# Graph network kernel: two own row slots and a ring per side for the edge chunks, low rows on GpSimd

**Profiler page.** How to read it: one execution, slowest core, us unless ns; L and a number is a source line. 1 busy time by engine, 2 the same in 40 slices (tenths; PEclk the granted TensorE clock), 3 DMA queues, 4 the chain that set the end, 5 groups by cost and what they waited for, 6 DMA issues and landing times.

```text
span 1760.5 us, 46492 instructions
## 1 busy us (share of the span) xinstructions
PE 1555.5 (88%) x13011; PEld 1203.9 (68%) x13012; DVE 923.0 (52%) x3136; ACT 804.4 (46%) x2168; POOL 199.2 (11%) x736
## 2 busy tenths in 40 slices
PE   0677889989888988888866999999999999999997
PEld 0423456656565665666445888888888888888886
DVE  3556789878788887887664222222222222222433
ACT  0357779878788887887654111111111111111000
POOL 1422222222111111111033000000000000000000
PEclk9999999999999999999788999999999999999999
DMA  2000000000000000000013000000000000002002
GB/s 95 1 1 1 1 2 0 1 1 0 1 1 1 1 1 1 1 1 1 1 52 119 22 21 21 19 21 21 21 21 19 19 21 21 21 18 99 22 25 77
DMA packets 29895, 34.85 MB, mean 20 GB/s; under 512 B 2648, under 2 KB 28741, under 8 KB 29672
## 3 DMA queue, kind: packets, MB, share of 16 engines
q1 hardware_dynamic: 29800, 33.88, 5.9%
HBM read 24.12 MB, written 9.75 MB: 19 GB/s over the span
## 4 chain that ended last, share of the span: by engine, by line
PE 77%; DVE 8%; issue 6%; ACT 3%; DVEq 2%; DMA 1%; POOLq 1%; SPq 1%; POOL 0%; ACTq 0%
PE ps L975 40%; PE ps L910 10%; PE ps L400 6%; PE ps L884 5%; PE ps L887 5%; PE ps L890 5%; PE ps L900 4%; PE ps L389 2%; DVE lo_rows L696 1%; DVEq L247 1%; DVE h L710 1%; DMA wgt_raw<-in_edge_weight 1%; DVE key_rows L698 1%; ACT lo_rows L462 1%; ACT wadj L474 1%
## 5 line engine op out<-in xcount | busy, mean ns | idle before, releaser
L975 PE MATMUL ps<-z,adj 128*128 128x256 f16 x6250 | 731.3, 273 | 3.4 <-DVE z L800 2.1
L975 PEld LDWEIGHTS ps<-z,adj 128*128 (+1 forms) x6250 | 609.6, 98 | 90.0 <-issue 4.8
L462 ACT ACTIVATE lo_rows<-lo_rows,scal 128x128 f16<-128x128 f16 x666 | 239.8, 400 | 81.1 <-DVE lo_rows L696 81.0
L884 PE MATMUL ps<-key_rows,lo_rows 128*128 128x400 f16 x666 | 235.0, 353 | 27.3 <-DVE key_rows L698 24.9
L910 PE MATMUL ps<-y,wadjT 128*128 (+1 forms) x1875 | 242.8, 277 | 4.3 <-ACT wadjT L486 2.3
L887 PE MATMUL ps<-key_rows,lo_rows 128*128 128x400 f16 x666 | 235.7, 354 | 2.6 <-ACT lo_rows L462 2.0
L890 PE MATMUL ps<-key_rows,lo_rows 128*128 128x400 f16 x666 | 235.9, 354 | 1.9 <-DVE lo_rows L702 1.0
L696 DVE TENSOR_SCALAR lo_rows<-iota_lo,scal 128x128 f16<-128x128 f16 x666 | 165.7, 249 | 109.7 <-issue 55.5
L910 PEld LDWEIGHTS ps<-y,wadjT 128*128 128x128 f16 x1875 | 182.1, 99 | 53.8 <-ACT wadjT L486 8.9
L363 POOL TENSOR_TENSOR scal<-tab,win_key 128x4 f32 (+1 forms) x666 | 144.9, 219 | 651.2 <-ACT lo_rows L462 273.6
L710 DVE TENSOR_TENSOR h<-ps,h 128x512 f32<-128x512 f32 (+1 forms) x325 | 203.6, 661 | 16.1 <-PE ps L910 15.8
(11 more groups left out here) (117 smaller groups left out, 1111.0 us busy)
## 6 DMA issues: line engine op xcount, KB each, us to landing
base_ring<-base_scratch SPq DMA_DIRECT2D x125, 128.0 KB, 2.0
x_scratch<-h SPq DMA_DIRECT2D x5, 640.0 KB, 2.9
base_scratch<-base_ring SPq DMA_DIRECT2D x25, 128.0 KB, 1.7
h<-x_scratch SPq DMA_DIRECT2D x1, 3200.0 KB, 11.3
h<-in_x SPq DMA_DIRECT2D x1, 3072.0 KB
result<-h SPq DMA_DIRECT2D x4, 640.0 KB
result<-h SPq DMA_DIRECT2D x1, 512.0 KB
w<-in_L_gnn_W SPq DMA_DIRECT2D x1, 256.0 KB, 10.7
```

The source lines that it names most:

```text
L462: nc.scalar.activation(rows[:, q, 1, :], rows[:, q, 0, :], ACT.Copy, scale=scal[:, s, q, 2:3]).then_inc(wh_made[s][q], 1)
L884: nc.tensor.matmul(ps[:, CNT + side, 0:NB * WIN], lo_rows[s][:, q, 0, :], keys, start=False, stop=True, skip_group_check=True)
L975: last = nc.tensor.matmul(ps[:, AGG + j, 0:width], adj[:, it * G + j, b, :], z[:, (1 - parity) * NB + b, half * D:half * D + width], start ...
```

**Old kernel.**

| | us |
|---|---|
| median of 3 runs (lowest, highest) | 1760.75 (1756.28, 1765.07) |
| profiled execution: its own time, its span | 1762.26, 1760.5 |
| TensorE matmul busy in the span | 1555.5 (88%) |
| VectorE, ScalarE, GpSimd busy | 923.0, 804.4, 199.2 |

**Reference program.**

```python
def layernorm(v):                       # per row, eps 1e-5
    return (v - mean(v)) / sqrt(var(v) + 1e-5)

h  = segment_sum(edge_weight[:, None] * x[src], dst) @ W0.T + b0
x1 = layernorm(x + h)
o = x1
for _ in range(5):
    agg = segment_sum(o[src], dst) / maximum(degree(dst), 1)[:, None]
    o = relu((0.1 * x1 + 0.9 * agg) @ W1)
return layernorm(x1 + o)
```

**Patch.** A window's first two chunks get slots of their side, one lane each, and every further chunk, one at a time, one of two ring slots of the same side; a window's count of chunks is no longer rounded up to an even one, only to at least two. The scalar tiles are gone: VectorE, ScalarE and GpSimd take a chunk's scalars from the table itself with a register as index, and the window's base is added in the key's instruction. For that VectorE and ScalarE, too, load the first chunks of the windows (16 registers a block). The low weight rows are made on GpSimd, all of them. TensorE no longer clears the banks with one-column matmuls; the first chunk's products start them, and all three rows are awaited ahead of a chunk's three matmuls.

```diff
-    Q = 2
-    FURTHER = 2
-    WL_DVE = 1
+    FIRST, RING = 2, 2
+    SLOTS = FIRST + RING
...
     def load_block(eng, regs, d, chunks=False):
         eng.reg_mov(regs[0], regs[WPB])
+        eng.reg_mov(regs[1], regs[WPB + 1])
         n = 2 if chunks else 1
-        eng.load(regs[1:1 + n * WPB], bounds[0:1, bass.ds(d, 1), 0:n, :].rearrange("o d m w -> o (d m w)"))
+        eng.load(regs[2:2 + n * WPB], bounds[0:1, bass.ds(d, 1), 0:n, :].rearrange("o d m w -> o (d m w)"))
...
     def all_steps(eng, pair, side, window, one_step):
-        one_step(side, eng.snap(pair + 1), eng.snap(pair + 2), None)
-        with eng.If(window[0] < window[1]):
-            with eng.Fori(window[0], window[1]) as step:
-                one_step(FURTHER, eng.snap(step + 1), eng.snap(step + 2), step)
+        start_, end, chunk0 = window
+        for q in range(FIRST):
+            one_step(q, q, eng.snap(pair + 1), eng.snap(pair + 2),
+                     None if chunk0 is None else eng.snap((chunk0 + q).with_bounds(min_val=0, max_val=NCHP - 1)))
+        shift = None if chunk0 is None else eng.snap(chunk0 + FIRST - start_)
+        with eng.If(start_ < end):
+            with eng.Fori(start_, end) as step:
+                slot = eng.snap((FIRST + (step & (RING - 1))).with_bounds(min_val=FIRST, max_val=SLOTS - 1))
+                one_step(FIRST, slot, eng.snap(step + 1), eng.snap(step + 2),
+                         None if chunk0 is None else eng.snap((step + shift).with_bounds(min_val=0, max_val=NCHP - 1)))
...
# GpSimd
-                    for q in range(Q):
-                        pool.wait_ge(key_made[s][q], before)
-                        pool.wait_ge(wh_made[s][q], before)
-                        pool.wait_ge(wl_made[s][q], before)
-                        nc.gpsimd.tensor_tensor(out=scal[:, s, q, :], in0=tab[:, chunk + q, :], in1=win_key[:, w, :],
-                                                op=ALU.subtract).then_inc(scal_ready[s][q], 1)
+                    rows = slots(lo_rows[side], slot)
+                    pool.wait_ge(lo_made[side][lane], this)
+                    nc.gpsimd.tensor_tensor(out=rows[:, 2, :], in0=rows[:, 0, :],
+                                            in1=tab[:, bass.ds(chunk, 1), 3].broadcast_to([P, P]),
+                                            op=ALU.mult).then_inc(wl_made[side][lane], 1)
...
# ScalarE
-                        nc.scalar.activation(rows[:, q, 1, :], rows[:, q, 0, :], ACT.Copy,
-                                             scale=scal[:, s, q, 2:3]).then_inc(wh_made[s][q], 1)
-                        if q >= WL_DVE:
-                            nc.scalar.activation(rows[:, q, 2, :], rows[:, q, 0, :], ACT.Copy,
-                                                 scale=scal[:, s, q, 3:4]).then_inc(wl_made[s][q], 1)
+                    nc.scalar.activation(rows[:, 1, :], rows[:, 0, :], ACT.Copy,
+                                         scale=tab[:, bass.ds(chunk, 1), 2]).then_inc(wh_made[side][lane], 1)
...
-                windows = load_block(act, regs, d)
+                windows = load_block(act, regs, d, True)
...
# VectorE
-                        dve.wait_ge(rows_used[s][q], before)
-                        dve.wait_ge(scal_ready[s][q], this)
-                        nc.vector.tensor_scalar(rows[:, q, 0, :], iota_lo[:], scal[:, s, q, 1:2], None,
-                                                ALU.is_equal).then_inc(lo_made[s][q], 1)
-                        nc.vector.tensor_scalar(key_rows[s][:, q], iota_key[:], scal[:, s, q, 0:1], None,
-                                                ALU.is_equal).then_inc(key_made[s][q], 1)
-                    for q in range(WL_DVE):
-                        dve.wait_ge(lo_made[s][q], this)
-                        nc.vector.tensor_scalar(rows[:, q, 2, :], rows[:, q, 0, :], scal[:, s, q, 3:4], None,
-                                                ALU.mult).then_inc(wl_made[s][q], 1)
+                    of = tab[:, bass.ds(chunk, 1), :].rearrange("p o k -> p (o k)")
+                    dve.wait_ge(rows_used[side][lane], before)
+                    nc.vector.tensor_scalar(rows[:, 0, :], iota_lo[:], of[:, 1:2], None,
+                                            ALU.is_equal).then_inc(lo_made[side][lane], 1)
+                    nc.vector.tensor_scalar(keys, iota_key[:], win_base[:, w:w + 1] if isinstance(w, int) else
+                                            win_base[:, bass.ds(w, 1)], of[:, 0:1],
+                                            ALU.add, ALU.is_equal).then_inc(key_made[side][lane], 1)
...
-                windows = load_block(dve, regs, d)
+                windows = load_block(dve, regs, d, True)
...
# TensorE
-                for bank in (CNT + side, WGT + side):
-                    nc.tensor.matmul(ps[:, bank, NB * WIN:NB * WIN + 1], identh[:], identh[:, 0:1],
-                                     start=True, stop=True, skip_group_check=True)
...
+                    first = lane == 0
+                    pe.wait_ge(key_made[side][lane], this)
+                    pe.wait_ge(wh_made[side][lane], this)
+                    pe.wait_ge(wl_made[side][lane], this)
+                    nc.tensor.matmul(ps[:, CNT + side, 0:NB * WIN], rows[:, 0, :], keys,
+                                     start=first, stop=True, skip_group_check=True)
+                    nc.tensor.matmul(ps[:, WGT + side, 0:NB * WIN], rows[:, 2, :], keys,
+                                     start=first, stop=True, skip_group_check=True)
+                    nc.tensor.matmul(ps[:, WGT + side, 0:NB * WIN], rows[:, 1, :], keys,
+                                     start=False, stop=True, skip_group_check=True).then_inc(rows_used[side][lane], 1)
```

More of the change, by code:

```diff
@@ L47, in gnn_resnorm_kernel @@
     HW = NW // 2
-    ROUND = 1.5 * 2 ** 23
     FAR = 4095
     ALPHA, EPS, LAYERS = 0.1, 1e-5, 5
-    Q = 2
-    FURTHER = 2
-    WL_DVE = 1
+    FIRST, RING = 2, 2
+    SLOTS = FIRST + RING
     G = 5
-    assert NB % G == 0 and NB <= KM and KC == 2 and NW * WIN <= FAR and NCH - 1 + Q <= NCHP and LAYERS % 2 == 1
+    assert NB % G == 0 and NB <= KM and KC == 2 and NW * WIN <= FAR and NCH + FIRST <= NCHP and LAYERS % 2 == 1
     at = [(nc.sbuf_base + 63) // 64 * 64]
@@ L102, in gnn_resnorm_kernel @@
     wadj = [wadj0, wadj1]
[L104 to L107, removed]
+    lo_rows0, o = place("lo_rows0", (P, SLOTS, 3, P), F16, o)
+    key_rows0, o = place("key_rows0", (P, SLOTS, NB, WIN), F16, o)
     bounds, o = place("bounds", (1, NB, 2, WPB), U16, o)
     first_bounds, o = place("first_bounds", (1, 4), U16, o)
[L111 removed]
+    win_base, o = place("win_base", (P, NWP), F32, o)
     iota_lo, o = place("iota_lo", (P, P), F16, o)
[L113 removed]
     assert o <= h_start
@@ L146, in gnn_resnorm_kernel @@
     o = shared
[L147 to L151, removed]
+    lo_rows1, o = place("lo_rows1", (P, SLOTS, 3, P), F16, o)
+    key_rows1, o = place("key_rows1", (P, SLOTS, NB, WIN), F16, o)
+    lo_rows, key_rows = [lo_rows0, lo_rows1], [key_rows0, key_rows1]
     tab, o = place("tab", (P, NCHP, 4), F32, o)
     iota_key, o = place("iota_key", (P, NB, WIN), F16, o)
+    wadjT, o = place("wadjT", (P, 2, 2, 2, P), F16, o)
     assert o <= nc.sbuf_usable_end
@@ L191, in gnn_resnorm_kernel @@
         sem(n) for n in ("rows_made", "rows_spread", "win_found", "win_turned", "bounds_made"))
-    bias_added, tab_used = sem("bias_added"), sem("tab_used")
+    bias_added = sem("bias_added")
     x1_ready, turned, hi_split, lo_split, product, z_hi, z_lo = (
         sem(n) for n in ("x1_ready", "turned", "hi_split", "lo_split", "product", "z_hi", "z_lo"))
-    scal_ready, lo_made, key_made, wh_made, wl_made, rows_used = (
-        [[sem(f"{n}{side}{q}") for q in range(Q)] for side in ("_even", "_odd", "_further")]
-        for n in ("scal_ready", "lo_made", "key_made", "wh_made", "wl_made", "rows_used"))
+    lo_made, key_made, wh_made, wl_made, rows_used = (
+        [[sem(f"{n}{side}{q}") for q in (*range(FIRST), "_ring")] for side in ("_even", "_odd")]
+        for n in ("lo_made", "key_made", "wh_made", "wl_made", "rows_used"))
     cnt_copied, wgt_hi, wgt_copied = sem("cnt_copied"), sem("wgt_hi"), sem("wgt_copied")
@@ L217, in gnn_resnorm_kernel @@
             agg_done: 1, deg_read: 1, scale_made: 1, agg_read: G, relu_done: 1, base_written: 1}
-    step_sems = scal_ready, lo_made, key_made, wh_made, wl_made, rows_used
+    step_sems = lo_made, key_made, wh_made, wl_made, rows_used
     BIAS.update({s: 1 for kind in step_sems for side in kind for s in side})
+    BIAS.update({rows_used[side][FIRST]: RING for side in range(2)})
     def count(s, n):
@@ L230, in slot_free, with chunk_of, end_of @@
         return item if j == 0 else item - 1
-    MOST = NWP * NCH // Q
+    MOST = NW // 2 * NCH
     def window_registers(eng, name):
-        return [eng.alloc_register(f"{name}{i}") for i in range(1 + 2 * WPB)]
+        return [eng.alloc_register(f"{name}{i}") for i in range(2 + 2 * WPB)]
```

(111 more changed lines are left out.)

13 lines of the change are left out of this document (6 added, 7 removed).

**Estimate beforehand.** The prediction took TensorE to run almost without a gap in the edge stage, idle only at block ends while registers load. Its terms, -56 + 35 + 25 + 10 = +14 us, gave 1775 us, range 1735 to 1820.

**Effect.** New time over old: 1.1425, so slower.

| | before | after |
|---|---|---|
| median, us (lowest to highest) | 1760.16 (1756.28 to 1765.07) | 2010.98 (2009.4 to 2013.6) |
| ratio, 95% interval | | 1.1425 (1.1392 to 1.1457) |
| profiled span, us | 1760.5 | 2007.6 |
| TensorE busy, share of the span | 1555.5, 88% | 1582.3, 79% |
| VectorE, ScalarE, GpSimd busy, us | 923.0, 804.4, 199.2 | 939.5, 721.0, 292.6 |

The kernel is 251 us slower. Nearly all of it lies in the edge stage, which begins at 90 us (not at 176 us as said above: by then the first block is done) and now ends at 1143 us instead of 895 us.

The account below looks back on a forecast made before the run.

Parts of the forecast that it names:

- The ring in the first blocks, +25 us: Edge stage, first three blocks: the ring of two waits on GpSimd's chain of 0.8 us a chunk, +25 us.
- 16 registers a block on VectorE and ScalarE and no longer 8, +35 us: Block starts: VectorE's load ended the idle time at about half of 25 blocks; 1.8 us more shows at most, +35 us.
- The removed work, -56 us: TensorE, edge stage: 70 fewer chunks at 0.51 us save 36 us, dropped clearing matmuls 20 us over 201 groups.
- The estimate of 595 chunks: Edge stage: about 595 chunk slots are left of 666 when counts need not be even.
- The strongest way to the other side: Edge stage: GpSimd keeps up at 0.5 us a chunk, longer loads hide, removals count fully: 1715 to 1735 us; faster 0.26.
- All three rows awaited before a chunk's first matmul, +10 us: TensorE, after each block's gap: awaiting all three rows adds about 0.4 us, +10 us.
- GpSimd as the limit, 0.8 us a chunk: Edge stage: GpSimd's low row, 0.47 us plus some 0.3 us between instructions, takes 0.8 us a chunk, over TensorE's 0.51.
- The picture of the stage: Edge stage, about 176 to 895 us: TensorE runs almost without a gap, standing still only at ends of eight-group blocks.

**Why the prediction was wrong.**

It forecast 1775 us (1735 to 1820), slower by a little, and the kernel takes 2010.98 us instead of 1760.16 us. The direction was right, and not only by luck: what the prediction did name, longer register loads and a ring of two, is in the slowdown, and without the part that it missed the kernel still took 1883.15 us. The time was far outside the range.

**What was missed, and the main cause.** The sum had no term for the order of ScalarE's two duties, because one hunk of the diff was passed over. Before, in blocks 1 to 22, ScalarE copied a finished window out of PSUM as soon as TensorE was done, and then made the next window's rows; the change makes the rows first. These rows wait for VectorE, VectorE's next step waits for the copy, and so what overlapped stands in a row. VectorE's wait for the copy grew from 56 to 180 us. With the old order put back alone, the wait fell to 56 us and the time to 1883.15 us, 128 us less. With the order swapped alone in the kernel before, that one took 1848.25 us (one execution), 88 us more. This is half of the loss, and shown from both sides.

**The ring in the first blocks, +25 us.** The prediction let GpSimd make a low row in 0.47 us, one chunk every 0.8 us, and let the ring of two slots wait on that in the first three blocks. The place was right, the size and the reason were wrong. With the order of before put back, the changed kernel was 68 us behind the kernel before with the longer register loads when block 3 began, 53 us of it from the first block. GpSimd's row was quicker than estimated (0.40 us). What was not priced were the hand-overs: with ring slots addressed by a register, an engine began some 0.5 us after the one that it waited for, and a chunk has three such hand-overs, VectorE to GpSimd to TensorE to VectorE, before its slot is free. Constant slot addresses, on top of the old order, shortened them in the first block from 0.55, 0.47 and 0.52 us to 0.31, 0.18 and 0.33 us (medians), and that block from 140.5 to 118 us, against 87 us in the kernel before. The slow round also left TensorE idle often, and its granted clock in the first block fell from 0.96 to 0.61; with constant slots it was 0.80, and TensorE's matmuls there were busy for 77.63 us and not 94.68. The 31 us by which the first block stays longer with constant slots are not told apart further: GpSimd's row in the round, the wait for all three rows and the clock are all in them. How much of the 53 us, or of the 22 us won back, is the clock's wasn't measured by itself.

**What else the constant slots gave.** They brought 44 us in all (1839.04 against 1883.15 us). Half of it lies behind the first block, where a standing of some 2.1 us ahead of VectorE's register load, at ten of the eleven turns of the loop over two blocks, is gone. The kernel before does not have this standing, the prediction had no term for it, and its cause stays open.

**16 registers a block on VectorE and ScalarE and no longer 8, +35 us.** Right. VectorE's load grew from 1.83 to 3.60 us, and the longer loads alone, in the kernel before, cost 38 us (1798.55 us).

**The removed work, -56 us.** The estimate of 595 chunks is exact: 595 ran, not 666. What that and the dropped clearing matmuls are worth was not isolated. Beyond block 3 the changed kernel with the old order loses little more than the standing at the loop's turns, so there what the removed work gave and what all else cost, VectorE's slower rows among it, about cancel. The strongest way to the other side that the prediction named, 1715 to 1735 us with these 56 us counted in full, does not follow from its own terms either, which give 1704 us.

**All three rows awaited before a chunk's first matmul, +10 us.** This was not isolated. TensorE's idle time ahead of that matmul was 27.3 us before and 171.1 us with the old order, 117.8 us of it ended by GpSimd's low row, but this holds the ring's waits too.

**GpSimd as the limit, 0.8 us a chunk.** GpSimd was not the limit: in the first block its rows kept it busy for 37.33 of 140 us, and it waited 98.8 us for VectorE's. It does slow VectorE: its row took 336 ns in the mean, and 248 ns with GpSimd idle. The Trainium skill (SBUF — State Buffer, "SBUF: two separate sides") says that GpSimd and a VectorE instruction that runs in a two-port mode or has two SBUF inputs hold a shared port pair in turn, for a whole instruction. The trace agrees that VectorE's row is longer beside GpSimd, 0.43 us against 0.25 us; that it waits for the whole of GpSimd's 0.40 us, it does not show, and in which mode the row ran, no run shows. What the slower rows cost is open: the runs that took GpSimd's work away gave it to ScalarE, whose copies then came later, and were slower, 1952.91 us against 1883.15 us with the old order, and 2045.1 us against 2010.98 us with the new.

**The picture of the stage.** The prediction took it to begin at 176 us and TensorE to run without a gap. It begins at 90 us, and its first 87 us, the first block, were already a chain of short waits between engines, which a longer hand-over lengthens directly.

**What to carry to other kernels.**

Read every hunk of a diff for the order in which one engine does its duties: where a copy that another engine needs stands behind work that waits for that same engine, the two wait for each other in turn (128 of 251 us here). In a shallow ring the hand-overs between engines add to the work in every round (1.54 of 2.87 us for two chunks here, 178.38 to 181.25 us in the trace); look for register-addressed operands behind each wait, and price them from a trace before adding such a ring. Busy time says little here: the changed kernel asks for less work in chunks and is 14% slower.

**What the runs showed of the hardware.**

An instruction with a register-addressed slot began about 0.5 us after the row that it waited for ended (medians 0.47 to 0.55 us in the first block), against 0.2 to 0.3 us with a constant slot and, where it takes one, a table entry addressed by a register (0.19 us in a window's own slot, 0.31, 0.18 and 0.33 us in the ring with fixed slots). At TensorE's row of the changed kernel each of the 193 ring chunks shows address instructions (two of 36 ns and one of 79 ns), which the variant with fixed slots doesn't have there:

```profile
L867 PEldq ALU_OP  x386: 36/36/42, 90.8 to 1039.3; - x193
L867 PEldq FUSED_REGOPS  x193: 79/79/89, 90.9 to 1039.1; - x193
```

They add up to 0.15 us, a third of the 0.47 us between GpSimd's row and TensorE's start; what the rest is, no run shows.
